# Four banks for the lead-in, an earlier send in the first batch, and tile copies placed behind the exponential, in a scan and expert kernel

### What is the reference?

```python
xn = layernorm(x)                                    # x: (16, 512, 512)
x_dbl = xn @ x_proj_w.T                              # 128 + 16 + 16 columns
delta = softplus(x_dbl[..., :128] @ dt_proj_w.T + dt_proj_b)
Bm, Cm = x_dbl[..., 128:144], x_dbl[..., 144:]
A = -exp(A_log)                                      # (512, 16)
# along the 512 tokens, for each channel d and state n:
state = exp(delta * A) * state + delta * Bm * xn
y = sum_n(state * Cm);  s = y + xn * D_param
top = top_k(xn @ gate_w + gate_b, 2)                 # of 8 experts
f = mean over the two chosen e of relu(xn @ expert_w[e] + expert_b[e])
out = x + s * silu(f)
```

### Which lines change?

In the lead-in, the four transposed blocks of x go to four PSUM banks and the two projections to two, where all went through one bank. In the first batch, SyncE sends the rows B and C of the second batch to memory, and loads them and the x of the third batch, at tiles 9 to 12 of its order, where that was at tiles 11 to 14. In every batch, ScalarE copies the turned rows of a tile, and issues the load of the rows two tiles on, after the exponential of the unit, where both stood before it.

```diff
--- before.py
+++ after.py
@@ -65,7 +65,7 @@
 ROWS_AT = (61, 63)
 FIRST_ROWS_AT = (61, 65)
 
-SEND_AT = (11, 11)
+SEND_AT = 11
 
 
 COPY_Y_AT = {27: 0, 41: 1, 57: 2, 8: 3}
@@ -316,6 +316,14 @@
         def delta_step(b, dt):
             return next_step(b, "NZ0") if dt == 0 else step_no(b, f"Z{dt}")
 
+        def step_bank(lead, name):
+
+            if not lead:
+                return proj_ps
+            return {"NT0": xt_ps[:].rearrange("p c q -> p (c q)"), "NT1": z_ps,
+                    "NT2": y_ps[:, 0].rearrange("p t q -> p (t q)"), "NT3": y_ps[:, 1].rearrange("p t q -> p (t q)"),
+                    "NX1": z_ps}.get(name, proj_ps)
+
         def bank_of(j):
             return (j if j <= AGAIN else j - 1) % DA_BANKS
 
@@ -478,20 +486,22 @@
                                 load_xo(b - 1, 3)
                     if nxt:
 
-                        if i == SEND_AT[b > 0]:
+
+                        k = i + (2 if b == 0 else 0)
+                        if k == SEND_AT:
                             send_bc(b + 1)
-                        if i == 11:
+                        if k == 11:
                             sp.wait_ge(bc_out, (b + 2) * 16)
                             next_b(b, 0)
-                        if i == 12:
+                        if k == 12:
                             next_b(b, 1)
                             next_c(b, 0)
-                        if i == 13:
+                        if k == 13:
                             next_c(b, 1)
                             if b < B - 2:
                                 load_x(b + 2)
                             next_b(b, 2)
-                        if i == 14:
+                        if k == 14:
                             next_c(b, 2)
                             next_b(b, 3)
                             next_cp(b, 0)
@@ -696,18 +706,18 @@
                 nc.scalar.activation(xn[:, tt, :], x_rows(b)[:, tt, :], ACT.Identity, scale=rstd[:, tt:tt + 1],
                                      bias=shift[:, tt:tt + 1]).then_inc(xn_ready, 1)
 
-            def copy_t(b, par, dt, no):
+            def copy_t(b, par, dt, no, lead=False):
                 act.wait_ge(proj_done, no + 1)
                 if dt == 0:
                     act.wait_ge(u_ready, from_start((b - 1) * DT))
                     act.wait_ge(xd_used, from_start((b - 1) * DT))
-                nc.scalar.activation(xT[:, par, dt, :], proj_ps[:], ACT.Copy).then_inc(proj_used, 1)
-
-            def copy_tok(b, pair, no):
+                nc.scalar.activation(xT[:, par, dt, :], step_bank(lead, f"NT{dt}")[:], ACT.Copy).then_inc(proj_used, 1)
+
+            def copy_tok(b, pair, no, lead=False):
                 act.wait_ge(proj_done, no + 1)
                 act.wait_ge(hot_ready, b)
                 nc.scalar.activation(tok[:, 2 * pair:2 * pair + 2, :],
-                                     proj_ps[:, 0:2 * PROJ].rearrange("p (t r) -> p t r", r=PROJ),
+                                     step_bank(lead, f"NX{pair}")[:, 0:2 * PROJ].rearrange("p (t r) -> p t r", r=PROJ),
                                      ACT.Copy).then_inc(proj_used, 1)
 
             def copy_dun(no):
@@ -831,9 +841,9 @@
             act.wait_ge(w_const, 9 * 16)
             nc.scalar.activation(a_sb[:], a_sb[:], ACT.Exp).then_inc(a_exp, 1)
             for dt in range(DT):
-                copy_t(0, 0, dt, step_no(None, f"NT{dt}"))
+                copy_t(0, 0, dt, step_no(None, f"NT{dt}"), True)
             for pair in range(2):
-                copy_tok(0, pair, step_no(None, f"NX{pair}"))
+                copy_tok(0, pair, step_no(None, f"NX{pair}"), True)
             copy_dun(step_no(None, "NR"))
             copy_bc(0, step_no(None, "NS"))
             for part in range(3):
@@ -849,8 +859,6 @@
                 tiles, relus, before = tiles_at(b), relus_at(b), relus_before(b)
                 copies, deltas = copies_at(b), deltas_at(b)
                 for j in range(UNITS):
-                    if j - LOAD_LAG in tiles and tiles[j - LOAD_LAG] + 2 < TILES:
-                        load_rows(b, par, tiles[j - LOAD_LAG] + 2)
                     if j in rows_at(b) and nxt:
                         load_rows(b + 1, 1 - par, rows_at(b).index(j))
                     if is_second(b) and j + UNITS in rows_at(0):
@@ -899,10 +907,6 @@
                         keep_delta(b + 1, 0)
                     elif name and name[0] == "Z":
                         keep_delta(b, int(name[1]))
-                    if j - EVAC_LAG in tiles:
-                        keep_turned(b, par, tiles[j - EVAC_LAG])
-                    if j - EVAC_LAG in tiles_over(b):
-                        keep_turned(0, 0, tiles_over(b)[j - EVAC_LAG])
                     if j in relus:
                         tile_relu(b, par, pair, relus[j])
                     if j + UNITS in before:
@@ -921,6 +925,12 @@
                         if j == LAST_SIG_AT[TT - 1][part] and is_last(b):
                             sigmoid(b - 1, TT - 1, part)
                     da_unit(b, j)
+                    if j - EVAC_LAG in tiles:
+                        keep_turned(b, par, tiles[j - EVAC_LAG])
+                    if j - EVAC_LAG in tiles_over(b):
+                        keep_turned(0, 0, tiles_over(b)[j - EVAC_LAG])
+                    if j - LOAD_LAG in tiles and tiles[j - LOAD_LAG] + 2 < TILES:
+                        load_rows(b, par, tiles[j - LOAD_LAG] + 2)
 
             over_batches(batch)
             copy_y(B - 1, 1, DT - 1)
@@ -1155,23 +1165,25 @@
             def bank_free(no):
                 pe.wait_ge(proj_used, no)
 
-            def turn_x(b, dt, no):
-                bank_free(no)
+            def turn_x(b, dt, no, to):
+                if to is proj_ps:
+                    bank_free(no)
                 if dt == 0:
                     pe.wait_ge(xn_ready, (b + 1) * TT)
                 for tt in range(TT):
-                    last = nc.tensor.matmul(proj_ps[:, tt * P:(tt + 1) * P], xn[:, tt, dt * P:(dt + 1) * P],
+                    last = nc.tensor.matmul(to[:, tt * P:(tt + 1) * P], xn[:, tt, dt * P:(dt + 1) * P],
                                             ident[:], start=True, stop=True, is_transpose=True)
                 last.then_inc(proj_done, 1)
 
-            def x_proj_gate(par, half, no):
-                bank_free(no)
+            def x_proj_gate(par, half, no, to):
+
+                bank_free(no if to is proj_ps else no - half)
                 for tt in (2 * half, 2 * half + 1):
                     for c in range(DT):
-                        last = nc.tensor.matmul(proj_ps[:, (tt % 2) * PROJ:(tt % 2 + 1) * PROJ],
+                        last = nc.tensor.matmul(to[:, (tt % 2) * PROJ:(tt % 2 + 1) * PROJ],
                                                 xT[:, par, c, tt * P:(tt + 1) * P], xwg_sb[:, c, :],
                                                 start=(c == 0), stop=(c == DT - 1), skip_group_check=True)
-                    last = nc.tensor.matmul(proj_ps[:, (tt % 2) * PROJ + R + 2 * N:(tt % 2 + 1) * PROJ],
+                    last = nc.tensor.matmul(to[:, (tt % 2) * PROJ + R + 2 * N:(tt % 2 + 1) * PROJ],
                                             ones[0:1, 0:1].to_broadcast([1, P]), gb_sb[0:1, :],
                                             start=False, stop=True, skip_group_check=True)
                 last.then_inc(proj_done, 1)
@@ -1258,11 +1270,11 @@
                                                 is_transpose=True, skip_group_check=True)
                 last.then_inc(pp_used, 1)
 
-            def steps_for(name, b, par, no):
+            def steps_for(name, b, par, no, lead=False):
                 if name[:2] == "NT":
-                    turn_x(b, int(name[2]), no)
+                    turn_x(b, int(name[2]), no, step_bank(lead, name))
                 elif name[:2] == "NX":
-                    x_proj_gate(par, int(name[2]), no)
+                    x_proj_gate(par, int(name[2]), no, step_bank(lead, name))
                 elif name == "NR":
                     turn_tok(0, R, no)
                 elif name == "NS":
@@ -1276,7 +1288,7 @@
             for name in LEAD_STEPS:
                 if name == "NX0":
                     pe.wait_ge(w_const, 9 * 16)
-                steps_for(name, 0, 0, step_no(None, name))
+                steps_for(name, 0, 0, step_no(None, name), True)
 
             def batch(b, par, pair):
                 steps, tiles, turns = steps_at(b), tiles_at(b), turns_at(b)
```

### Where does the old version spend its time?

One profiled execution on the slowest core, in us unless ns is written; L12 is line 12 of the kernel. 1 busy time (PEld: TensorE's weight loads), 2 busy tenths in 40 slices (PEclk: granted clock), 3 DMA queues, 4 the chain that ended last, 5 costly groups with the idle time before them and its releaser, 6 DMA issues.

```text
span 2071.5 us, 30721 instructions
## 1 busy us (share of the span) xinstructions
PE 1829.8 (88%) x8944; PEld 1215.3 (59%) x8944; DVE 1874.0 (90%) x2600; ACT 1482.9 (72%) x2946; POOL 1864.6 (90%) x1004
## 2 busy tenths in 40 slices
PE   3797998989899898998989999898998989989895
PEld 2564655656566565655656566565665656556563
DVE  4886999998999989999898999989999899999997
ACT  3765768686787867768677686866778687686664
POOL 2977999999999999999999899998998999999996
PEclk8899999989999899999999999999998999999997
DMA  8769889798998979889898998979989898998995
GB/s 308 269 222 361 269 312 357 272 372 257 355 317 289 374 247 370 282 313 353 264 379 258 332 337 278 370 244 368 301 301 357 262 383 264 341 337 264 385 304 144
DMA packets 279351, 640.78 MB, mean 309 GB/s; under 512 B 22272, under 2 KB 22784, under 8 KB 268944
## 3 DMA queue, kind: packets, MB, share of 16 engines
q1 hardware_dynamic: 185776, 446.36, 60.8%
q10 hardware_dynamic: 68832, 125.34, 16.5%
q0 software_dynamic: 24576, 67.13, 11.3%
HBM read 516.58 MB, written 122.16 MB: 308 GB/s over the span
## 4 chain that ended last, share of the span: by engine, by line
PE 40%; ACT 16%; DMA 13%; issue 11%; DVE 11%; POOL 7%; SPq 2%; ACTq 0%; DVEq 0%; POOLq 0%
PE z_ps L1221 20%; DMA xn<-in_x 6%; PE y_ps L1237 5%; ACT scan_ps L769 4%; POOL dbx L548 4%; PE proj_ps L1171 4%; DVE scan_ps L1065 3%; DMA bc_rows<-bc_row 3%; DMA b_sb<-bc_rows 3%; PE y_ps L1255 3%; DVE p_sb L1075 2%; PE xt_ps L1206 2%; DVE h_sb L1065 2%; ACT r_sb L790 1%; PE z_ps L1223 1%
## 5 line engine op out<-in xcount | busy, mean ns | idle before, releaser
L548 POOL TENSOR_TENSOR dbx<-b_sb,u_sb 128x1024 f32<-128x1024 f32 x512 | 1240.4, 2566 | 74.7 <-issue 43.4
L1065 DVE TENSOR_TENSOR_SCAN scan_ps<-scan_ps,dbx 128x512 f32<-128x512 f32 x704 | 855.0, 1220 | 105.8 <-ACT scan_ps L769 100.3
L1221 PE MATMUL z_ps<-w_sb,xsT 128*128 128x512 f32 x1920 | 902.1, 614 | 34.7 <-issue 17.1
L769 ACT ACTIVATE scan_ps<-delta,a_sb 128x512 f32<-128x512 f32 x1024 | 699.7, 686 | 282.1 <-DVE p_sb L1075 262.1
L1221 PEld LDWEIGHTS z_ps<-w_sb,xsT 128*128 128x128 f32 x1920 | 359.8, 198 | 412.0 <-issue 410.4
L1237 PE MATMUL y_ps<-ident,p_sb 128*128 128x128 f32 x2816 | 416.5, 283 | 108.9 <-DVE p_sb L1075 108.4
L1075 DVE TENSOR_TENSOR p_sb<-scan_ps,c_sb 128x512 f32<-128x512 f32 x704 | 472.6, 671 | 6.3 <-issue 3.5
L559 POOL TENSOR_TENSOR pp_sb<-h_sb,c_sb 128x1024 f32<-128x1024 f32 (+1 forms) x192 | 418.1, 2178 | 57.4 <-PE y_ps L1255 34.7
L1237 PEld LDWEIGHTS y_ps<-ident,p_sb 128*128 128x128 f32 x2816 | 334.2, 145 | 228.4 <-DVE p_sb L1075 135.1
L1065 DVE TENSOR_TENSOR_SCAN h_sb<-scan_ps,dbx 128x512 f32<-128x512 f32 x320 | 388.0, 1212 | 16.6 <-ACT scan_ps L769 11.4
L790 ACT ACTIVATE r_sb<-z_ps 128x512 f32<-128x512 f32 x240 | 141.7, 590 | 70.2 <-PE z_ps L1223 69.6
(11 more groups left out here) (134 smaller groups left out, 1456.0 us busy)
## 6 DMA issues: line engine op xcount, KB each, us to landing
w_sb<-in_ew SPq DMA_DIRECT2D x240, 1024.0 KB, 7.6
b_sb<-bc_rows SPq DMA_DIRECT2D x64, 1024.0 KB, 11.9
ys_rows<-r_sb ACTq DMA_DIRECT2D x240, 256.0 KB, 6.3
xs<-xs_rows ACTq DMA_DIRECT2D x238, 256.0 KB
c_sb<-bc_rows SPq DMA_DIRECT2D x64, 512.0 KB, 14.1
c_sb<-bc_rows SPq DMA_DIRECT2D x16, 1024.0 KB, 15.0
xo<-in_x SPq DMA_DIRECT2D x64, 256.0 KB, 9.5
out<-acc SPq DMA_DIRECT2D x64, 256.0 KB, 8.4
```

Of the source, the lines that this page charges most:

```text
L548: nc.gpsimd.tensor_tensor(dbx[:, k % DBX_PAIRS], b_sb[:, 2 * m:2 * m + 2, :], u_sb[:, dt % 2, :].unsqueeze(1).to_broadcast([P, 2, T]), ALU ...
L769: nc.scalar.activation(scan_ps[:, bank_of(j), :], delta[:, dt % 2, :], ACT.Exp, scale=a_sb[:, dt, n:n + 1]).then_inc(da_ready, 1)
L1065: nc.vector.tensor_tensor_scan(state, bank, dbx[:, j // 2 % DBX_PAIRS, r % 2, :], 0.0, ALU.mult, ALU.add).then_inc(scanned, 1)
L1221: nc.tensor.matmul(z_ps[:], xsT[:, slot, c, :], w_sb[:, i % WRING, c, :], start=(c == 0), stop=False)
```

### What were the times without the change?

| what | value |
|---|---|
| median of 3 runs | 2082.07 us (2073.28 to 2083.14) |
| the profiled execution's own time, and its span | 2073.28 us, 2071.5 us |
| TensorE (PE) busy | 1829.8 us, 88% |
| VectorE (DVE) busy | 1874.0 us, 90% |
| GpSimd (POOL) busy | 1864.6 us, 90% |
| ScalarE (ACT) busy | 1482.9 us, 72% |
| granted TensorE clock, mean | 0.95 |

### What happened to the run time?

Run time went down by 0.99%.

The changed kernel took 2058.99 us (median of 4 runs, 2058.74 to 2060.12), against 2080.89 us before (median of 4 runs, 2073.28 to 2083.14). The ratio is 0.9901, with a 95% interval from 0.9879 to 0.9924. That is 0.99% of 2080.89 us, 20.6 us faster, between 15.8 and 25.2 us; the two medians lie 21.9 us apart, as the ratio is not exactly that of the medians. The forecast was 2067 us, a ratio of 0.9928, and its range of 2047 to 2084 us held the time. One run of a kernel further down, the one that loads x first, took 3091.02 us at a mean granted clock of 0.557, where all the others had 0.94 to 0.97, and its ratio leaves that run out.

A forecast was written before the change was run, and what follows sets the result against it. GpSimd, busy 90% of the span, was taken to set the pace in steady batches, with VectorE and TensorE nearly as full. The terms 2.5 + 8 + 4 = 14.5 us off 2082 gave 2067 us, range 2047 to 2084 us.

The forecast's parts named there:

- The lead-in: Before the first batch: four banks hide three copies of 0.61 us and drop one of 0.46 us; 2.5 us faster.
- The first boundary: First batch: B and C sent two tiles sooner, x starting some 3 us sooner on an emptier queue; 8 us faster.
- The placing: Order on ScalarE, exponentials ahead of copies: GpSimd gains only where it waited for TensorE, 34.7 us in all; 4 us faster.
- The way to the other side: Later copy of turned rows holds TensorE up 0.1 us at each of 240 tiles, 24 us, ending at 2096 us.

### Why the forecast held, and which terms were mis-sized

The main cause of the 20.6 us is in the first two batches and ahead of them. With the four-bank lead-in alone the kernel was 7.1 us faster (4.2 to 10.0), with the sooner send and loads alone 8.1 us (4.8 to 11.6), and with both 15.2 us (9.6 to 20.8). The exponential ahead of the tile's copy takes 0.4 us off an undisturbed steady batch; its share of the total, some 5 us, is not clear of noise.

- **The lead-in, forecast at 2.5 us, gained 7.1 (5.4 by the medians).** What was forecast came: three copies of 0.61 us and one of 0.46 us left the chain, and from the first transpose to the first projection TensorE took 4.4 us in all four traces with four banks, and 7.3 us in all four with one bank. The term was too small because it took the matmuls behind as fixed. They are not. From the first projection to the transposes behind the projections TensorE took 9.5 us before and 7.2 us in the changed kernel. But that stretch varies with the lead-in unchanged: 9.5 to 9.7 us in three traces with one bank and 13.4 in a fourth, 7.2 us in two traces with four banks and 9.4 in the other two. The first scan started at 46.2, 46.3, 46.2 and 51.7 us with one bank, and at 41.7, 41.6, 44.0 and 46.2 with four (the last where VectorE stood behind GpSimd, as told further down), 4.2 us sooner on the average. How much of the 7.1 us the four banks bring by the speed of the matmuls stays open.
- **The first boundary, forecast at 8 us, gained 8.1.** The size was right, and so was the statement that x would start only some us sooner, held by the scatters, on an emptier queue: with this edit alone x left at 169.26 instead of 171.68 us, and ScalarE's wait for x fell from 10.5 to 0.6 us. But the forecast put the weight on that wait. With x loaded first, and B and C behind it, the wait for x vanished and only 2.3 us (0.2 to 4.4) were gained, because GpSimd then stood 8.9 us ahead of its first product with the new B, where it had stood 5.2. GpSimd's waits lay beside ScalarE's; the sooner send removed both, and the 8.1 us belong to the two together.
- **The placing, forecast at 4 us, gained 2.9 alone (between 6.4 faster and 0.6 slower) and some 5 on top of the others, neither clear of noise.** The sum was near, the mechanism was not, so its nearness is luck. The forecast took GpSimd for the engine that sets the pace, though VectorE was busy longer (1874.0 against 1864.6 us), and said that only GpSimd's waits for TensorE (34.7 us) could be won back. They fell to 26.2 us, but the lasting step in a steady batch is VectorE's wait of 0.33 us for one exponential at unit 12. The shortest batches went from 124.3 to 123.9 us, and back to 124.3 with the copies alone put back ahead. Thirteen batches of 0.4 us would make 5 us, which is an estimate. The traces do not bear the sum out: batches 2 to 14 took 1623.2 us before, 1619.7 in the changed kernel, 1623.4 with the placing alone and 1619.5 with the lead-in alone, which leaves the placing out. The disturbed batches differ by more than the step.
- **The way to the other side did not come.** The feared hold of TensorE by later copies exists: its wait for xsT ahead of the next turn rose from 20.8 to 41.5 us. But its wait for the ReLU ahead of a tile's matmuls fell in return, from 16.1 to 5.5 us, and the kernel showed no loss.
- **The sum.** 14.5 us were forecast, 20.6 measured, and by the ratios 4.6 of the 6.1 missing lie in the lead-in (2.9 by the medians).

### What carries over to other kernels?

Do not take the matmuls of a cold lead-in as fixed, nor price it by one trace: here the same projections took 9.5 or 13.4 us in kernels with the same lead-in. Where two engines wait at one boundary for two loads, moving one load ahead can lengthen the wait for the other (5.2 to 8.9 us here); count the gain only from what removes both. Where an engine feeds a busier one, put the work that the busier one waits for first within the unit: at a place without slack the copy ahead of it cost 0.4 us in every undisturbed batch, while the total of the waits moved the other way (100.3 to 110.3 us).

### What did the runs show of the hardware?

**The same TensorE work in the lead-in took either of two times.** With the four-bank lead-in, the first eight projections took 1.38 us in the changed kernel and 2.58 us with only the copies and row loads put back, and the next eight 1.41 and 2.20 us. The latter's timeline of TensorE:

```profile
17.39 1.91 PE L1174 MATMUL y_ps<-ident,xn 128*128 128x128 f32 x8
20.09 2.58 PE L1183 MATMUL proj_ps<-xwg_sb,xT 128*128 128x168 f32 x8 [0.78 <-ACT xT L714]
...
25.56 1.41 PE L1183 MATMUL z_ps<-xwg_sb,xT 128*128 128x168 f32 x8
```

The granted clock stands at 1.00 from 20 to 25 us in both, so it doesn't tell the two apart. 2.58 against 1.38 us is a factor of 1.9, near that between 1.2 and 2.4 GHz; that the clock was the cause is argued from this alone. With the one-bank lead-in all four groups of eight took 2.58 to 2.61 us in the trace of the kernel that loads x first, and 2.58, 1.74, 1.41 and 1.41 us in that of the kernel before. The Trainium skill, "TensorE: Matmul & The Clock Gate", Part 1, says that the number of slow matmuls at a kernel's start varies from run to run for the same kernel, and these traces agree. What is won there is partly lost again: after it the granted clock is 0.50 from 30 to 40 us in the changed kernel, where it was 1.00 before, and the two matmuls of the step NZ0 took 2.08 instead of 1.13 us.

**VectorE stood still behind GpSimd once.** Four small operations with one tile as input (d_diag, 128x128) take 0.86 us in the kernel with the lead-in alone, and 5.12 us in the changed kernel with the copies and row loads put back, where GpSimd's first products started 0.4 us behind the first of them:

```profile
38.03 5.12 DVE L1125 TENSOR_SCALAR d_diag<-ident,dpar_sb 128x128 f32<-128x128 f32 x4
43.08 0.28 DVE L1021 TENSOR_TENSOR_SCAN proj_ps<-seg,proj_ps 128x64 f32<-128x64 f32 x1
```

and GpSimd in the same kernel:

```profile
38.42 9.25 POOL L558 TENSOR_TENSOR dbx<-b_sb,u_sb 128x1024 f32<-128x1024 f32 x4 [34.90 <-DVE u_sb L987]
```

Instruction by instruction, the third of the four starts at 38.42 us, as the first product does, and ends at 40.85 us, where that product ends at 40.76; the fourth ends at 43.15 us, where the second product ends at 43.07. All that VectorE had won in that lead-in is gone: the first scan starts at 46.16 us, as before. With the lead-in alone GpSimd started 0.2 us later, at 38.63 us; the last of the four had started at 38.62 us, and none was held. The Trainium skill, "SBUF — State Buffer", Who interferes with whom, says that a VectorE operation such as tensor_scalar in its two-port mode and a GpSimd operation exclude each other, and the one that comes second blocks in full. The trace agrees in that two operations of 0.28 us lasted until a GpSimd product ended; it does not show the mode. That this was the cause was not tested by a run of its own.
